# Products of two units back to back in a causal attention block

**Trace summary.** The page is one execution under the profiler, slowest core; times in us unless marked ns, Lnnn a source line. Parts: engine busy times, 40 slices in busy tenths (PEclk is TensorE's granted clock), DMA queues, the critical chain, the costliest instruction groups (busy, mean ns, idle before and its releaser), DMA issues.

```text
span 697.3 us, 16263 instructions
## 1 busy us (share of the span) xinstructions
PE 602.0 (86%) x4808; PEld 326.0 (47%) x4808; DVE 494.3 (71%) x1245; ACT 444.7 (64%) x894; POOL 468.5 (67%) x657
## 2 busy tenths in 40 slices
PE   1458999898997999998898989899999999998851
PEld 1224455555454555555454545455555555454330
DVE  3157867787786778787687878787979887888122
ACT  2202767776757677776568677777768686767641
POOL 7421766768687576768576776767687876757642
PEclk9995999999999999999999999999999999999985
DMA  7323040404122141404112131404131212200100
GB/s 158 86 60 103 7 124 3 128 18 111 36 67 78 20 115 22 122 20 116 34 50 80 32 114 23 124 17 116 30 101 45 71 55 48 73 17 17 33 16 15
DMA packets 83914, 43.72 MB, mean 63 GB/s; under 512 B 30672, under 2 KB 83728, under 8 KB 83728
## 3 DMA queue, kind: packets, MB, share of 16 engines
q1 hardware_dynamic: 82752, 42.34, 23.3%
q10 hardware_dynamic: 1072, 0.27, 0.2%
HBM read 8.66 MB, written 4.19 MB: 18 GB/s over the span
## 4 chain that ended last, share of the span: by engine, by line
PE 41%; POOL 16%; ACT 15%; issue 11%; SPq 9%; DVE 4%; DMA 3%; ACTq 0%; POOLq 0%; DVEq 0%
PE pv_ps L402 13%; PE max_ps L427 10%; ACT probs L538 9%; POOL probs L815 7%; PE score_ps L380 6%; SPq L290 4%; DMA q_rows<-m_parts 3%; POOL ln L784 2%; ACT z L564 2%; SPq L318 2%; PE score_ps L383 2%; PE aux_ps L473 2%; PE aux_ps L462 2%; PE aux_ps L411 1%; PE score_ps L387 1%
## 5 line engine op out<-in xcount | busy, mean ns | idle before, releaser
L625 DVE TENSOR_REDUCE neg_max<-max_ps 128x1 f32<-128x352 f32 (+15 forms) x768 | 376.2, 525 | 139.8 <-PE max_ps L427 138.5
L538 ACT ACTIVATE probs<-score_ps 128x512 f32<-128x512 f32 x640 | 344.3, 605 | 88.6 <-PE score_ps L380 68.6
L815 POOL TENSOR_SCALAR_AFFINE_SELECT probs<-probs 128x512 f32<-128x512 f32 x256 | 280.1, 1107 | 152.3 <-ACT probs L538 152.0
L427 PE MATMUL max_ps<-k_max,q_rows 104*128 104x32 bf16 (+15 forms) x1024 | 244.9, 306 | 18.6 <-DVE neg_max L625 10.2
L427 PEld LDWEIGHTS max_ps<-k_max,q_rows 104*128 104x128 bf16 x1024 | 122.7, 149 | 139.8 <-DVE neg_max L625 81.8
L402 PE MATMUL pv_ps<-probs,v_ones 128*32 128x512 f32 (+3 forms) x2048 | 182.3, 452 | 6.4 <-POOL probs L815 2.9
L380 PE MATMUL score_ps<-q_rows,k_rows 107*128 107x512 bf16 x256 | 90.5, 396 | 22.3 <-ACT probs L538 17.7
L402 PEld LDWEIGHTS pv_ps<-probs,v_ones 128*32 128x32 f32 x2048 | 47.9, 110 | 73.7 <-issue 57.6
L383 PE MATMUL score_ps<-q_rows,k_rows 107*128 107x384 bf16 x256 | 77.8, 331 | 0.3 <-ACT probs L538 0.3
L564 ACT ACTIVATE z<-x,ln 128x128 f32<-128x128 f32 x64 | 26.4, 483 | 61.4 <-POOL ln L823 61.4
L384 PE MATMUL score_ps<-q_rows,k_rows 107*128 107x128 bf16 x256 | 56.1, 219 | 0.0
(11 more groups left out here) (86 smaller groups left out, 541.3 us busy)
## 6 DMA issues: line engine op xcount, KB each, us to landing
q_rows<-q SPq DMA_DIRECT2D x144, 128.0 KB
xa<-in_L_attn_x_dram SPq DMA_DIRECT2D x16, 256.0 KB, 4.6
xr<-in_L_attn_x_dram SPq DMA_DIRECT2D x64, 64.0 KB, 2.5
out_dram<-o_sb SPq DMA_DIRECT2D x64, 64.0 KB, 2.1
k_max<-kf SPq DMA_DIRECT2D x16, 144.0 KB
k_max<-kf SPq DMA_DIRECT2D x16, 108.0 KB
q_rows<-one_hot SPq DMA_DIRECT2D x3, 512.0 KB, 6.7
q_rows<-m_parts SPq DMA_DIRECT2D x96, 8.0 KB, 2.5
```

The costliest lines, as they stand in the source:

```text
L427: s = pe.matmul(max_ps[:, k % 3, n * width:n * width + width], half[:, i:8 * T:NTILE], k_max[ring][0:K_MAX, n64, PAIR * second:PAIR * seco ...
L538: act.activation(probs[kind][:, 512 * n:512 * n + 512], score_ps[:, (ring + chunk) % 3], ACT.Exp, scale=SCALE).then_inc(exp_done, 1)
L625: dve.tensor_reduce(neg_max[:, p, tiles[0]:tiles[0] + n], src, AX_X, ALU.max, negate=True).then_inc(max_done, 1)
L815: pool.affine_select(out=v, in_=v, compare_op=ALU.is_ge, fill=0.0, base=0, pattern=[[0, 4], [1, TQ], [TQ, 8]], channel_multiplier=-1).then ...
```

**Old kernel.**

| | before |
|---|---|
| time, median of 3 | 698.55 us |
| profiled execution, its own time | 699.03 us |
| its span in the trace | 697.3 us |
| granted TensorE clock, mean | 0.957 |
| TensorE busy | 602.0 us (86%) |
| VectorE busy | 494.3 us (71%) |
| ScalarE busy | 444.7 us (64%) |
| GpSimd busy | 468.5 us (67%) |
| 100 to 604 us: TensorE, VectorE, ScalarE, GpSimd busy | 472.0, 395.5, 357.0, 367.5 of 504 us |
| mean of one exp, of one reduction of tiles, of one mask | 605, 525, 1107 ns |
| masks of a unit 7: start, length | 362.80 us, 2.13 us |
| products of that unit 7: start | 366.42 us |

**Reference program.**

```python
def _L0_attn_ref(x, Wc_down, Wq_up, Wkv_up, Wc_proj):
    latent = x @ Wc_down
    q = (latent @ Wq_up).reshape(Bsz, Tlen, N_HEAD, HEAD_DIM)
    kv = latent @ Wkv_up
    k, v = (kv[..., :HEAD_DIM], kv[..., HEAD_DIM:])
    att = jnp.einsum('bthd,bsd->bhts', q, k) * (1.0 / np.sqrt(HEAD_DIM))
    att = jnp.where(causal[None, None], att, -jnp.inf)
    att = jax.nn.softmax(att, axis=-1)
    y = jnp.einsum('bhts,bsd->bthd', att, v).reshape(Bsz, Tlen, C)
    return y @ Wc_proj

def _L0_ffn_ref(x, ternary_weight, bias, act_scale):
    scale = jnp.maximum(act_scale, 1e-05)
    x_dq = jnp.clip(jnp.round(x / scale), -127.0, 127.0) * scale
    w = ternary_weight.astype(jnp.float32) - 1.0
    return jnp.einsum('bsi,oi->bso', x_dq, w) + bias

x = x + _L0_attn_ref(_layernorm(x), ...)
x = x + _L0_ffn_ref(_layernorm(x), ...)
```

**Change tried.** The products of an even slot go from the middle to the end of it, and those of an odd slot from the middle to its beginning, so that two groups of products follow each other. In even slots the first two places of tiles follow each other after the first two chunks of scores; in odd slots the tiles of place 0 come before the first chunk. The fourth chunk of scores comes after the auxiliary matmul of a slot. Four waits that act once, in turn 1, go to the beginning of slot 0. No other engine's list changes, and no instruction is added or removed.

```diff
-                    next(steps, None)
-                    next(steps, None)
-                    if m:
-                        maxima(it - 1, rm, 4 * slot)
-                    if b:
-                        products(it - 2, rb, slot)
-                    if m:
-                        maxima(it - 1, rm, 4 * slot + 1)
-                    next(steps, None)
+                    if slot % 2 == 1:
+                        if b:
+                            products(it - 2, rb, slot)
+                        if m:
+                            maxima(it - 1, rm, 4 * slot)
+                        next(steps, None)
+                        if m:
+                            maxima(it - 1, rm, 4 * slot + 1)
+                        next(steps, None)
+                        next(steps, None)
+                    else:
+                        next(steps, None)
+                        next(steps, None)
+                        if m:
+                            maxima(it - 1, rm, 4 * slot)
+                            maxima(it - 1, rm, 4 * slot + 1)
+                        next(steps, None)
                     if m:
                         maxima(it - 1, rm, 4 * slot + 2)
-                    next(steps, None)
                     if slot == 0 and c:
                         turn_products(it, it - 3, 1, "Yb")
...
+                    next(steps, None)
                     if m:
                         maxima(it - 1, rm, 4 * slot + 3)
+                    if slot % 2 == 0 and b:
+                        products(it - 2, rb, slot)
```

More of the change, by code:

```diff
@@ L439, in turn @@
                         steps = scores(it - 1, rm, slot - B_FROM)
-                    next(steps, None)
-                    next(steps, None)
-                    if m:
-                        maxima(it - 1, rm, 4 * slot)
-                    if b:
-                        products(it - 2, rb, slot)
-                    if m:
-                        maxima(it - 1, rm, 4 * slot + 1)
-                    next(steps, None)
+                    if slot == 0 and isinstance(it, int) and it == 1:
+                        pe.wait_ge(w_loaded, 16 * N_WEIGHTS)
+                        pe.wait_ge(act_set, 2 + PARTS * PARTS + 2)
+                        pe.wait_ge(hot_moved, 16 * N_HOT)
+                        pe.wait_ge(pool_set, POOL_SET)
+                    if slot % 2 == 1:
[15 more added lines that the diff above has]
+                        next(steps, None)
                     if m:
                         maxima(it - 1, rm, 4 * slot + 2)
-                    next(steps, None)
                     if slot == 0 and c:
```

**Effect.** The edit cost 7.4% of the run time.

The kernel takes 748.89 us (median of 6 runs) where it took 698.01 us: 50.9 us longer, ratio 1.0738 (95% interval 1.0699 to 1.0776). The profiled execution took 753.87 us, its span in the trace is 752.2 us, and the mean granted clock is 0.931 where it was 0.957.

The account below looks back on a forecast made before the run. The prediction took TensorE to bound the kernel where the change acts. Borders saved 23 us and bunching gave back 10, leaving about 13 us and hence 686 us, 8 in 10 between 675 and 699.

Parts of the forecast that it names:

- the slower case: Score and tile banks: bunching starves ScalarE and VectorE, each pair waits 0.30 us against 0.24 saved; 704 us, slower 0.19.
- TensorE bounds the kernel there: Steady part: TensorE busy 472.0 of 504 us, VectorE, ScalarE and GpSimd 395, 357 and 368, so saved TensorE time shortens turns.
- The borders: TensorE between bf16 matmuls and fp32 products: each pair loses 0.10 us going in and 0.14 coming out, 23 us over 96.
- The cost of bunching: Around each pair: ScalarE and VectorE briefly run dry, TensorE later waits for them; 0.1 us a pair, 10 us in all.
- Two groups in a row: Even unit's products directly before the next odd unit's: TensorE sends no scores or tiles for about 2.1 us.
- The masks: Tightest odd unit: masks end 1.5 us before its products, about enough since the even unit's products now fill the time before.

**Why the prediction was wrong.**

It forecast 686 us, faster by 12 us, with 0.73 on faster. The kernel takes 748.89 us, 50.9 us longer than the 698.01 us of before, beyond the range of 675 to 699 us and beyond the slower case of 704 us.

**The main cause.** The products are TensorE's own work: they use none of the score and tile banks, and while they run ScalarE and VectorE empty those banks. One group in the middle of each slot spread this relief evenly. Moved to the slot's ends, it comes in lumps, and more of TensorE's time goes in waits. With the products alone moved into pairs the kernel took 744.14 us, 46.8 us more. With the same order and light consumers (half of each exp, 32 columns of each tile in the reductions) the pairs cost 681.77 - 676.42 = 5.4 us. So 41 of the 47 us hang on how much work ScalarE and VectorE have to do. The runs don't divide them between the two. The traces point to VectorE first. TensorE's waits for its reductions are 25.5 us in 500, where they were 7.0; its waits for exps did not grow. In the chain of work that ended last VectorE's share rises from 4 to 12% and ScalarE's falls from 15 to 11%. That full tile banks are what holds TensorE up, step by step, is read from these waits. In a turn at full clock in both kernels TensorE's idle time grows from 2.36 to 5.17 us and its busy time from 35.40 to 36.37 with the same instructions, so a part of its waiting probably lies inside its busy time.

**TensorE bounds the kernel there.** This was half right. It was busy 35.5 of 37.7 us in a turn, but VectorE was busy 31.0 of them. In slots 2-3, 8-9 and 10-11 it was closer: 5.59 of 5.92 us, 4.96 of 5.19 and 5.45 of 5.55. The change lengthened these to 6.78, 5.56 and 6.37 us. The prediction read averages over the steady part (VectorE 395 of 504 us) and saw slack that half of the slots did not have. The busy share is no full measure either: with the products alone in pairs slots 8-9 kept their 5.19 us. And in the whole change slots 0-1 lost most, 0.97 us, with VectorE at 5.19 of 6.45 us. There the order counts too. The auxiliary matmul of slot 1 waits for a normalisation that stands in VectorE's list behind tiles which TensorE now sends only after the pair, and in the light kernel these slots still lost 0.45 us. That this order is why was read from the waits and not tried by itself.

**The borders, 0.24 us a pair and 23 us in all.** The prediction counted as saved one changeover from bf16 matmuls to products, 0.10 us, and one back, 0.14 us, in each pair. The size was about right. A pair over 768 columns takes 1.43 us, one border out and not two, and in the light kernel two pairs of slots in which TensorE is never stopped gain 0.30 and 0.32 us. The change from fp32 to bf16 is not what costs most of it. In the kernel before, an auxiliary matmul in fp32 on the whole array has almost no border:

```profile
351.91 0.22 PE L384 MATMUL score_ps<-q_rows,k_rows 107*128 107x128 bf16 x1
351.96 1.08 PE L477 MATMUL aux_ps<-xnT,wdq 128*128 128x512 f32 x2
352.88 0.31 PE L427 MATMUL max_ps<-k_max,q_rows 104*128 104x352 bf16 x1
```

It starts 0.05 us after a bf16 matmul of 128 columns, which is what 128 columns take when 352 take 0.15. The next bf16 one starts 0.92 us after it, where products over as many columns take 1.00; the auxiliary matmul at 348.56 us takes 0.86, the bare time of 512 columns. So 0.06 us at most go out with the type, and 0.14 with the products, which use four groups of 32 columns of the array where their neighbours use all of it. The Trainium skill has a reason for that in "TensorEngine Tiling (Array Packing)", section Key Properties: a change of tiling mode drains TensorE. The trace agrees with that rule; no run here tells it from the four sets of weights that a group of products loads.

**The cost of bunching, 0.1 us a pair and 10 us in all.** This is the step that failed. The prediction let 0.1 us of each pair go back because ScalarE and VectorE run dry during a pair and TensorE then waits for them. The measured loss is 46.8 us in 96 pairs, 0.49 us each; with the 0.24 us saved, 0.73 us a pair went back for the products alone, over seven times the estimate. In the turns that ran at full clock throughout it was 0.61 to 0.67 us, so a lower clock is not what made it. The whole change gave back 50.9 / 96 + 0.24 = 0.77 us a pair. Three banks were counted as 1.8 us of work for ScalarE and 1.6 for VectorE against a gap of 2.1 us, so as nearly enough. But a bank count bounds what a full queue can bridge, and the queue was not full, nor did it catch up later: with the products in pairs ScalarE stood idle for 2.98 us around one pair, where it was 1.62 before, and VectorE for 1.77 us, shortly after TensorE itself had waited 0.46 us for VectorE. The slower case of the prediction had this mechanism, priced at 0.30 us.

**Two groups in a row** were thought to make the gap that costs. They are not needed for it. With the even products alone at the end of their slot the kernel took 731.54 us, 34.4 us more, and with the odd ones alone at the beginning of theirs 717.42 us, 20.3 us more, though scores and tiles lie between the groups in both. So the place in the slot costs by itself. That what counts is how long TensorE sends scores and tiles without products in between fits the first, whose waits for reductions rose from 7.0 to 18.7 us in 500. It does not fit the second, where they were 4.3 and slots 0-1 lost 0.95 us with TensorE waiting for a copy of ScalarE and a normalisation of VectorE. Why the second costs 20.3 us was not tried further.

**The fourth chunk was not priced at all.** The change also puts the last chunk of scores behind the auxiliary matmul. ScalarE takes its list in order, so the copy of the auxiliary result comes after that chunk's exp, and VectorE's subtraction after the copy: its wait grew from 0.7 to 7.7 us in 500, and TensorE's waits for exps at its first line of scores from 13.0 to 22.4. Alone this made 725.27 us, 27.9 us more. In the full change it overlaps with the rest: with the fourth chunk (and the four waits of turn 1) put back the kernel took 737.03 us, so it accounts for about 12 of the 50.9 us there. The order of chunks and tiles in odd slots alone gave 701.88 us, 4.5 us more, but beside the pairs it helped: 744.14 us without it and 737.03 with it.

**The masks**, which GpSimd sets ahead of the products, were judged rightly to be in time: by TensorE's waits the products stood for GpSimd 2.9 us in the whole kernel before and 1.7 us after.

**The clock** is a part that the prediction left out, and the smaller one. The mean fell from 0.957 to 0.931, and 0.069 x 752.2 - 0.043 x 697.3 = 22 us would be the price if all of it lay on the path. Most did not. Twelve turns of the steady part took 3.8 us more each on average, and the one of them that ran at full clock throughout in both kernels took 41.54 us against 37.76, the same 3.8 us more. Slots 6-7 took 8.89 us at 0.81 after, 8.72 at full clock and 8.76 at 0.81 before. The change with its fourth chunk put back lost 39.7 us at 0.952. With the pairs alone the clock did cost: slots 6-7 took 11.05 us at 0.69 in two of the last four turns, against 8.50 at full clock, and of the 40.9 us that twelve turns lost 10 to 14 are left to the turns with a lower clock in them. For the whole change its part was not separated further.

**What to carry to other kernels.**

Where an engine feeds others through a few banks, the place of its own work between the feeds is part of the schedule: here moving it cost 46.8 us and saved changeovers of 23. Before gathering such work to save a switching cost, read the busy time of the consumers in each stretch of the turn, not their mean: a consumer that has little to spare in a stretch can't make up for a gap in it. Price an instruction that moves past another for each engine that takes its results in order.

**What the runs showed of the hardware.**

With the products alone in pairs, two turns in a row had the same order and nearly the same waits of TensorE in slot 6, 0.41 and 0.55 us in one and 0.41 and 0.54 us in the next, both for VectorE. In the first the clock stayed at 1.00, which is 2.4 GHz, and slots 6-7 took 8.50 us. In the second its mean there was 0.69, so TensorE ran partly at 1.2 GHz, the pair of products took 3.58 us to the next score instead of 1.87, and the slots took 11.05 us. The slots 0 to 5 just before took the same times in both turns to 0.01 us (7.64, 6.31 and 5.92 against 7.63, 6.30 and 5.93), so what TensorE did just before does not tell the two apart, and the same order of work can meet either clock.

A fall of the clock cost next to nothing in slots 6-7 of the kernel before, where TensorE stood idle for 1.90 of 8.72 us at full clock: they took 8.76 us at a mean of 0.81 and 8.72 at 1.00.

A pair of products shows no border inside: two units took 1.43 us for 768 columns, 1.29 us of it at the rate of a single group, and 0.14 us the border out.

Between bf16 matmuls, fp32 on the whole array cost next to nothing going in (a start 0.05 us after 128 columns) and 0 to 0.06 us coming out, and fp32 products on four groups of 32 columns 0.10 and 0.14 us.
